# Eight layers on one Trainium2 chip: issuing the key copies of the last attention in another order

## The chip, the cores and the metric

The kernel runs on the eight cores of one Trainium2 chip. Each core works on two of the sixteen batches, alone; no core waits for another. The time is device microseconds (us) of the slowest core, and the median of several executions is compared. A core has TensorE (PE: matrix products, which land in PSUM), VectorE (DVE), ScalarE (ACT), GpSimd (POOL) and SyncE (SP). Here SP computes nothing: it issues the DMA transfers, in the order of its program, and it can wait on a semaphore between two of them.

## What is computed

The reference chains eight layers over x (16 batches of 56 tokens, 128 features): an attention over the 1500 context rows of the batch, or over the tokens, alternates with a feed-forward layer. The change touches the seventh, the last attention. Its core, cut short:

```python
q = (q_input @ W_Q + b_Q).reshape(B, LQ, 16, 8).transpose(0, 2, 1, 3)
k = (kv_input @ W_K + b_K).reshape(B, LK, 16, 8).transpose(0, 2, 1, 3)
v = (kv_input @ W_V + b_V).reshape(B, LK, 16, 8).transpose(0, 2, 1, 3)
sim = jnp.einsum('bhqd,bhkd->bhqk', q, k) / jnp.sqrt(8.0)
sim = jnp.where(key_padding_mask[:, None, None, :], neg_inf, sim)
out = jnp.einsum('bhqk,bhkd->bhqd', softmax(sim), v)   # then @ W_O + b_O
```

There are 16 heads of 8 features, 56 queries and 1500 keys a batch. The layer before it (a small feed-forward) and the layer after it (eight experts) follow the reference in the same way.

## The kernel before

The program is a sequence of blocks. In a block each engine runs its own list of instructions, with semaphores between them; at the end of a block all five engines meet, and only then does the next block begin. Two blocks matter here. `combine_heads` ends the attention before, runs the small feed-forward layer, and beside it prepares the last attention for the first of the core's two batches. `attend_sets` is the last attention itself.

**Keys in two parts.** Products in single precision are made of parts: the keys of a batch are a high part (`kh`, written by ScalarE from PSUM, line 2443, three pieces of 500 keys) and a low part (`kl`, what is left, written by VectorE, line 2450, three pieces). Both lie as 128 features by 1500 keys. The scores are made a set of four heads at a time, so the 32 features of a set have to stand on partitions 0 to 31, again on 32 to 63 (both high) and on 64 to 95 (low). [...] Row 96 of `KS` gets the mask (`remap_mask`, line 2420). Each set has its own semaphore, which is full when its three copies have landed.

**Who waits for them.** In `attend_sets` a loop runs over eight groups, a set of a batch each. For a group TensorE makes six pieces of scores (line 2579; 112 query rows by 500 keys), and VectorE takes the largest of each piece (line 2817). TensorE then turns the maxima (line 2611), VectorE writes them beside the queries (line 2825), TensorE makes the scores again with the maxima taken off (line 2599), ScalarE takes the exponential (line 2718), and TensorE weighs the values (line 2625). Three places in PSUM hold scores, so a piece of the next group has to wait until a place has been reduced. TensorE fills some gaps with products that nobody reads (line 116).

**The second batch.** Its keys are projected between the scores of the first three groups (line 2426). The two parts lie in the same `kh` and `kl`, so ScalarE must not write the first piece before all copies of the first batch have been read out. It waits for the semaphores of all four sets:

```python
if b > 0 and i == 0:
    for g in range(SETS):
        act.wait_ge(s.ks_in[b - 1][g], 16 * 3)
```

Behind ScalarE's piece stands VectorE's (`low_keys`), which in VectorE's list comes between the maxima of the third and the fourth piece of scores. When the second batch's parts are there, SP copies them as well.

**The order on SP.** In `combine_heads` SP issues five loads (`load_sets`), then the copies of sets 0 and 1 and the mask; in `attend_sets` the copies of sets 2 and 3, four small loads of the output weights (line 2536), the second mask, and the twelve copies of the second batch.

Of the kernel before, what the change touches and what calls it, by code (L numbers as in the profile page):

```python
# [7 lines left out]
F32 = mybir.dt.float32  # L8
# [15 lines left out]
BANKS = 3  # L24
# [17 lines left out]
SETS = 4  # L42
# [178 lines left out]
class Kernel(Stack):  # L221
# [1864 lines left out]
    def combine_heads(self, b, heads, s):  # L2086
# [7 lines left out]
        with ExitStack() as ctx:  # L2094
# [12 lines left out]
            @block.sync  # L2107
            def _(sp):
                self.load_sets(sp, s)
                self.remap_keys(sp, s, 0, range(2))  # L2110

            @block.gpsimd
            def _(g):
# [287 lines left out]
        sp.dma_start(s.cT[1][:, :], t["ctxT"][LATER[1]]).then_inc(s.ct_in, 16)  # L2401


    def remap_keys(self, sp, s, b, sets):
        sp.wait_ge(s.kh_in, BANKS * b + BANKS)
        for g in sets:
            for r in range(2):
                sp.dma_start(s.KS[b][32 * r:32 * r + 32, g, :].bitcast(F32),
                             s.kh[32 * g:32 * g + 32, :].bitcast(F32)).then_inc(s.ks_in[b][g], 16)
            if g == 0:  # L2410
                sp.wait_ge(s.kl_in, BANKS * b + BANKS)
            sp.dma_start(s.KS[b][64:96, g, :].bitcast(F32),
                         s.kl[32 * g:32 * g + 32, :].bitcast(F32)).then_inc(s.ks_in[b][g], 16)
            if g == 1 and b == 0:
                self.remap_mask(sp, s, b)


    def remap_mask(self, sp, s, b):
# [42 lines left out]
    def attend_sets(self, s3):  # L2461
# [10 lines left out]
        with ExitStack() as ctx:  # L2472
# [58 lines left out]

            @block.sync
            def _(sp):
                self.remap_keys(sp, s3, 0, range(2, SETS))
                for h in range(SETS):
                    sp.dma_start(WOS[QUAD * h:QUAD * h + 8, :, :], self.t["L3_xattn_W_O"].rearrange(
                        "(g h j) d -> h j g d", g=SETS, h=SETS)[h]).then_inc(wos_in, 16)
                self.remap_mask(sp, s3, 1)
                self.remap_keys(sp, s3, 1, range(SETS))
                sp.wait_ge(wos_in, 16 * SETS)  # L2540

            @block.tensor
# [402 lines left out]
```

## Time and profile before

| | us |
|---|---|
| time, median of 3 executions (lowest, highest) | 512.23 (509.85, 513.03) |
| time of the profiled execution | 511.18 |
| its longest core, core 3, from the first to the last instruction | 509.4 |
| the other seven cores | 504.7 to 508.6 |
| busy on core 3: TensorE, VectorE, ScalarE | 456.7, 358.6, 259.6 |
| end of the profile's chain that ended last, as far back as it goes | from 481.41 |
| `combine_heads`, then `attend_sets`, on core 3 | from about 393.5, from 415.2 |

The profiled execution's time is 1.8 us more than the span of its longest core. Unless another core is named, all rows are of core 3. A span is the time from the first to the last instruction, and the rows of a timeline count from its start. The mean granted clock of TensorE was 0.977 to 0.989 of full speed over the cores.

### The profile page before, as it was taken

What the parts mean: (1) busy time and instruction counts of PE and PEld (TensorE: products, weight loads), DVE (VectorE), ACT (ScalarE), POOL (GpSimd) and SP (SyncE); (2) the same over time, 40 slices, a digit from 0 to 9 for tenths busy, and PEclk for the clock granted to TensorE, in tenths of its full rate; (3) what the DMA queues carried; (4) which work ended last, traced back from release to release, by engine and by line L of the source; (5) the groups of instructions that cost most, each with busy time, mean ns of one, the idle gap of its engine ahead of it and who ended that gap; (6) DMA issues with size and microseconds to landing.
All of it is one profiled execution on the core that took longest, in us unless ns stands there. A gap on an engine that the chain in (4) does not pass through costs nothing. (4 is left out here: it accounts for less than half of the span.)

```text
span 509.4 us, 10102 instructions; the slowest of 8 cores (504.7 to 509.4 us)
## 1 busy us (share of the span) xinstructions
PE 456.7 (90%) x3913; PEld 389.8 (77%) x3913; DVE 358.6 (70%) x892; ACT 259.6 (51%) x489; POOL 91.5 (18%) x125
## 2 busy tenths in 40 slices
PE   4988999999997799998889988899999986999894
PEld 4786879999786376797776977799998774777784
DVE  4359599996585768835768855888885645878345
ACT  2248778884413255544257924676453612555252
POOL 3024334520002000000022031451100422000110
PEclk9999999999999989999989999999999998999998
DMA  4133479999450679985100013186000451620000
GB/s 98 21 85 84 116 232 204 278 259 215 102 121 3 212 214 247 188 191 141 30 1 1 1 62 81 34 228 187 1 1 2 113 114 35 135 51 3 3 2 5
DMA packets 59886, 52.22 MB, mean 103 GB/s; under 512 B 9636, under 2 KB 53294, under 8 KB 59838
## 3 DMA queue, kind: packets, MB, share of 16 engines
q1 hardware_dynamic: 59306, 51.32, 40.9%
q8 instruction: 31, 0.51, 0.4%
q10 hardware_dynamic: 532, 0.26, 0.2%
q14 instruction: 17, 0.14, 0.1%
HBM read 46.72 MB, written 0.09 MB: 92 GB/s over the span
## 5 line engine op out<-in xcount | busy, mean ns | idle before, releaser
L116 PE MATMUL PS<-all_ident 128*128 128x128 f32 x626 | 85.0, 289 | 10.3 <-PEq L231 6.1
L116 PEld LDWEIGHTS PS<-all_ident 128*128 128x128 f32 x626 | 79.6, 203 | 12.5 <-issue 11.6
L869 DVE TENSOR_TENSOR l0f_hl<-l_P,l0f_hh 128x448 fp32r<-128x448 f32 x64 | 46.3, 771 | 6.6 <-ACT l0f_hh L812 6.0
L804 ACT ACTIVATE l_P<-PS,l_P 128x448 f32<-128x448 f32 x64 | 40.3, 640 | 13.1 <-PE PS L738 13.1
L2017 ACT CAST l2att_PT<-PS 125x512 fp32r<-125x512 f32 x42 | 21.9, 595 | 29.7 <-PE PS L1949 29.7
L2817 DVE TENSOR_REDUCE l3att_parts<-PS 112x1 f32<-112x500 f32 x48 | 30.2, 670 | 6.4 <-PE PS L2579 5.9
L812 ACT CAST l0f_hh<-l_P 128x448 fp32r<-128x448 f32 x64 | 34.6, 569 | 0.0
L2057 DVE TENSOR_REDUCE l2att_neg<-PS 128x1 f32<-128x1500 f32 x14 | 24.1, 1719 | 10.2 <-PE PS L1942 10.2
L1179 ACT ACTIVATE l_P<-l_P,l1c_small 128x500 f32<-128x500 f32 x24 | 16.8, 702 | 25.4 <-DVE l1c_small L1229 25.4
L2063 DVE TENSOR_TENSOR l2att_PT<-PS,l2att_PT 125x512 fp32r<-125x512 f32 x42 | 26.3, 680 | 2.4 <-ACT l2att_PT L2017 2.4
L753 PE MATMUL PS<-l0f_hh,l_cTs 128*128 128x448 f32 x64 | 24.1, 377 | 1.2 <-DVE l0f_hl L869 1.2
L736 PE MATMUL PS<-l_cTs 128*128 128x448 f32 x64 | 23.7, 370 | 1.6 <-ACT l_P L804 1.5
L832 POOL CAST l_cTs<-l0f_w 128x512 fp32r<-128x512 f32 x16 | 12.2, 764 | 64.4 <-PE PS L755 33.9
L755 PE MATMUL PS<-l0f_hh,l_cTs 128*128 128x448 f32 x64 | 23.5, 367 | 0.0
L754 PE MATMUL PS<-l0f_hl,l_cTs 128*128 128x448 f32 x64 | 23.5, 367 | 0.0
L737 PE MATMUL PS<-l_cTs 128*128 128x448 f32 x64 | 23.3, 365 | 0.0
L738 PE MATMUL PS<-l_cTs 128*128 128x448 f32 x64 | 23.3, 364 | 0.0
L2026 ACT ACTIVATE l_P<-PS,l2att_neg 128x1500 f32<-128x1500 f32 x14 | 21.5, 1538 | 3.3 <-DVE l2att_neg L2057 3.3
L834 POOL TENSOR_TENSOR l_cTs<-l0f_w,l_cTs 128x512 fp32r<-128x512 f32 x16 | 22.7, 1419 | 1.3
L1949 PEld LDWEIGHTS PS<-all_ident,l_P 128*125 128x125 f32 x168 | 20.2, 187 | 3.0 <-DVE l_P L2071 2.2
L1949 PE MATMUL PS<-all_ident,l_P 128*125 128x128 f32 x168 | 20.9, 274 | 1.2 <-DVE l_P L2071 1.2
L1986 PE MATMUL PS<-l2att_PT,l_cc 125*128 125x256 f32 x72 | 21.3, 296 | 0.2 <-issue 0.2
(589 smaller groups left out, 1146.4 us busy)
## 6 DMA issues: line engine op xcount, KB each, us to landing
all_stock<-in_ctxT SPq DMA_DIRECT2D x12, 750.0 KB, 7.6
l0f_w<-in_L_ffn_W SPq DMA_DIRECT2D x16, 256.0 KB, 4.1
all_stock<-in_L_ffn_w SPq DMA_DIRECT2D x16, 256.0 KB
l_spare<-in_ctx SPq DMA_DIRECT2D x6, 672.0 KB
l0f_GB<-l0f_gates SPq DMA_DIRECT2D x8, 448.0 KB, 7.1
l_cT<-in_ctxT SPq DMA_DIRECT2D x4, 750.0 KB, 7.1
l_W<-in_ctx SPq DMA_DIRECT2D x4, 672.0 KB
l_QC<-in_ctxT SPq DMA_DIRECT2D x2, 750.0 KB, 10.8
```

The lines of the kernel that those rows point to most:

```text
L116: pe.matmul(self.PS[:, bank, 0:128], self.ident[:, :], self.ident[:, :], start=True, stop=True)
L736: pe.matmul(h, w1h[s][:, cols], tokens(XTh, half), start=True, stop=False)
L753: pe.matmul(y, w2h[s][:, cols], hh[:, half, c, :], start=(c == 0), stop=False)
L754: pe.matmul(y, w2h[s][:, cols], hl[:, half, c, :], start=False, stop=False)
L755: mm = pe.matmul(y, w2l[s][:, cols], hh[:, half, c, :], start=False, stop=(c == FCHUNKS - 1))
L804: act.activation(hf[i % RING], PS[:, c, 0:HALF_TOK], ACT.Gelu, bias=b1[:, e, c:c + 1]).then_inc(h_in, 1)
L812: act.copy(hh[:, half, c, :], hf[i % RING]).then_inc(hh_in, 1)
L869: v.tensor_tensor(hl[:, half, c, :], hf[i % RING], hh[:, half, c, :], ALU.subtract).then_inc(hl_in, 1)
L1949: mm = pe.transpose(PS[0:CHUNK, 3 * s1 + g, 128 * j:128 * j + 128], P[s1][:, at:at + CHUNK], ident[:, :])
L2057: v.tensor_reduce(neg[:, s:s + 1], E, XY_AXES, ALU.max, negate=True).then_inc(top_in, 1)
L2063: v.tensor_tensor(PT[:, 4 * g:4 * g + 4, at, 1, :], PS[0:CHUNK, 3 * s1 + g, :].rearrange("k (c r) -> k c r", r=128), PT[:, 4 * g:4 * g + 4 ...
L2817: v.tensor_reduce(parts[:, u % 2, half, i:i + 1], PS[0:HROWS, PLACES[p], 0:BANK_KEYS], X_AXIS, ALU.max, negate=True).then_inc(top_in, 1)
```

## The change

SP's copies of the first batch all move into `combine_heads`. It waits for the high parts, issues the six high copies of sets 0, 1 and 2, waits for the low parts, issues the low copy of set 0, the two high copies of set 3, the low copy of set 1, the mask, and the low copies of sets 2 and 3. In `attend_sets` six copies fewer stand ahead of the output weights. The helper is split in two; the copies of the second batch keep their order.

```diff
             def _(sp):
                 self.load_sets(sp, s)
-                self.remap_keys(sp, s, 0, range(2))
+                sp.wait_ge(s.kh_in, BANKS)
+                for g in range(SETS):
+                    self.remap_high(sp, s, 0, g)
+                    if g == 2:
+                        sp.wait_ge(s.kl_in, BANKS)
+                        self.remap_low(sp, s, 0, 0)
+                for g in range(1, SETS):
+                    self.remap_low(sp, s, 0, g)
+                    if g == 1:
+                        self.remap_mask(sp, s, 0)
...
-    def remap_keys(self, sp, s, b, sets):
...
+    def remap_high(self, sp, s, b, g):
+        for r in range(2):
+            sp.dma_start(s.KS[b][32 * r:32 * r + 32, g, :].bitcast(F32),
+                         s.kh[32 * g:32 * g + 32, :].bitcast(F32)).then_inc(s.ks_in[b][g], 16)
+
+
+    def remap_low(self, sp, s, b, g):
+        sp.dma_start(s.KS[b][64:96, g, :].bitcast(F32),
+                     s.kl[32 * g:32 * g + 32, :].bitcast(F32)).then_inc(s.ks_in[b][g], 16)
...
             def _(sp):
-                self.remap_keys(sp, s3, 0, range(2, SETS))
                 for h in range(SETS):
                     sp.dma_start(WOS[QUAD * h:QUAD * h + 8, :, :], self.t["L3_xattn_W_O"].rearrange(
                         "(g h j) d -> h j g d", g=SETS, h=SETS)[h]).then_inc(wos_in, 16)
                 self.remap_mask(sp, s3, 1)
-                self.remap_keys(sp, s3, 1, range(SETS))
+                sp.wait_ge(s3.kh_in, 2 * BANKS)
+                for g in range(SETS):
+                    self.remap_high(sp, s3, 1, g)
+                    if g == 0:
+                        sp.wait_ge(s3.kl_in, 2 * BANKS)
+                    self.remap_low(sp, s3, 1, g)
                 sp.wait_ge(wos_in, 16 * SETS)
```

No other engine's list changes. On SP, from its last load in `combine_heads` (`l_P` from `in_ctxT`) to the end of the first batch's copies in `attend_sets`, there stood before (`UNCONDITIONAL_BRANCH` marks the end of a block and the start of the next):

```order
L2401 DMA l_P<-in_ctxT 128x1500
L2408 DMA l3att_KS<-l3att_kh 32x1500 x2
L2412 DMA l3att_KS<-l3att_kl 32x1500
L2408 DMA l3att_KS<-l3att_kh 32x1500 x2
L2412 DMA l3att_KS<-l3att_kl 32x1500
L2420 DMA l3att_KS<-l_P 1x4x1500
L2094 UNCONDITIONAL_BRANCH
L2532 UNCONDITIONAL_BRANCH
L2408 DMA l3att_KS<-l3att_kh 32x1500 x2
L2412 DMA l3att_KS<-l3att_kl 32x1500
L2408 DMA l3att_KS<-l3att_kh 32x1500 x2
L2412 DMA l3att_KS<-l3att_kl 32x1500
```

At the same place there stands now, up to the second mask in `attend_sets` (the lines are those of the changed kernel):

```order
L2410 DMA l_P<-in_ctxT 128x1500
L2415 DMA l3att_KS<-l3att_kh 32x1500 x6
L2420 DMA l3att_KS<-l3att_kl 32x1500
L2415 DMA l3att_KS<-l3att_kh 32x1500 x2
L2420 DMA l3att_KS<-l3att_kl 32x1500
L2426 DMA l3att_KS<-l_P 1x4x1500
L2420 DMA l3att_KS<-l3att_kl 32x1500 x2
L2094 UNCONDITIONAL_BRANCH
L2538 UNCONDITIONAL_BRANCH
L2541 DMA l3att_WOS<-in_L_xattn_W_O 8x4x128 x4
L2426 DMA l_cTs<-l_P 1x4x1500
```

All twelve copies and the mask now stand ahead of the branch; the low copy of set 0 is the seventh copy instead of the third, the mask has ten copies ahead of it instead of six, and behind the branch the output weights come first.

## Rows read from the trace of the kernel before

**Rows 1.** Timeline of ACT: start, duration, operation, [idle before, releaser].
```profile
423.84 0.68 ACT L2443 ACTIVATE l3att_kh<-PS,all_X 128x500 fp32r<-128x500 f32 x1 [5.54 <-DMA l3att_KS<-l3att_kl]
...
431.68 1.29 ACT L2718 ACTIVATE l_QC<-PS 125x1344 f32<-125x1344 f32 x1 [0.20 <-PE PS L2599]
```

**Rows 2.** Timeline of DVE, same columns.
```profile
418.78 1.85 DVE L2817 TENSOR_REDUCE l3att_parts<-PS 112x1 f32<-112x500 f32 x3 [0.61 <-PE PS L2579]
424.55 0.74 DVE L2450 SCALAR_TENSOR_TENSOR l3att_kl<-PS,all_X,l3att_kh 128x500 fp32r<-128x500 f32 x1 [3.92 <-ACT l3att_kh L2443]
...
427.33 0.16 DVE L2848 TENSOR_TENSOR l3att_negs<-l3att_negm,l3att_negs 112x2 fp32r<-112x2 f32 x1
```

**Rows 3.** Timeline of PE, first three groups of the last attention.
```profile
419.03 1.00 PE L2426 MATMUL PS<-l_P,all_XN 128*128 128x500 f32 x2
...
421.21 1.28 PE L116 MATMUL PS<-all_ident 128*128 128x128 f32 x10
426.02 1.20 PE L2579 MATMUL PS<-l3att_KS,l3att_QB 97*112 97x500 f32 x2 [3.52 <-DVE l3att_parts L2817]
427.01 1.91 PE L116 MATMUL PS<-all_ident 128*128 128x128 f32 x8
428.71 0.58 PE L2611 MATMUL PS<-all_ident,l3att_negs 112*3 112x112 f32 x2
...
429.51 1.25 PE L2426 MATMUL PS<-l_P,all_XN 128*128 128x500 f32 x2
...
434.51 0.35 PE L2611 MATMUL PS<-all_ident,l3att_negs 112*3 112x112 f32 x2
...
434.94 1.00 PE L2426 MATMUL PS<-l_P,all_XN 128*128 128x500 f32 x2
```

**Rows 4.** Windows: length, busy (count) of PE, PEld, DVE, ACT, POOL, PEclk, DMA share, GB/s.
```profile
423.00:424.00 1.00, 0.00 (x0) 0.00 (x0) 0.00 (x0) 0.16 (x1) 0.03 (x1) 1.00 0.15 41
...
427.00:428.00 1.00, 1.00 (x6) 0.99 (x5) 0.93 (x5) 0.00 (x0) 0.00 (x0) 0.50 0.00 0
...
430.00:431.00 1.00, 1.00 (x5) 0.54 (x4) 1.00 (x2) 0.20 (x1) 0.00 (x0) 0.99 0.00 0
```

**Rows 5.** Timeline of SP: start and duration of an issue; both batches' copies.
```profile
401.77 1.20 SPq L2408 DMA_DIRECT2D l3att_KS<-l3att_kh  x2
405.81 0.51 SPq L2412 DMA_DIRECT2D l3att_KS<-l3att_kl  x1
...
408.26 0.87 SPq L2420 DMA_DIRECT2D l3att_KS<-l_P  x1
...
418.61 0.98 SPq L2412 DMA_DIRECT2D l3att_KS<-l3att_kl  x1
...
436.68 1.17 SPq L2408 DMA_DIRECT2D l_cTs<-l3att_kh  x2
...
445.72 0.94 SPq L2412 DMA_DIRECT2D l_cTs<-l3att_kl  x1
```

**Rows 6.** Line L2412, low copies of both batches: from issue to landing.
```profile
DMA to landing us min/median/max: 2.6/3.9/5.0
```

**Rows 7.** Timelines of cores 2 and 4: first key product, first exponential.
```profile
416.11 1.00 PE L2426 MATMUL PS<-l_P,all_XN 128*128 128x500 f32 x2
428.21 1.29 ACT L2718 ACTIVATE l_QC<-PS 125x1344 f32<-125x1344 f32 x1 [0.20 <-PE PS L2599]
...
417.24 1.00 PE L2426 MATMUL PS<-l_P,all_XN 128*128 128x500 f32 x2
431.18 1.29 ACT L2718 ACTIVATE l_QC<-PS 125x1344 f32<-125x1344 f32 x1 [0.76 <-PE PS L2599]
```

**Rows 8.** Last DVE row of combine_heads, core 3; then core 1's, and its first copies.
```profile
414.35 0.35 DVE L211 TENSOR_SCALAR all_XN<-all_X,l2m_mv,l2m_rstd 128x128 f32<-128x128 f32 x1
...
412.51 0.35 DVE L211 TENSOR_SCALAR all_XN<-all_X,l2m_mv,l2m_rstd 128x128 f32<-128x128 f32 x1
...
401.56 1.20 SPq L2408 DMA_DIRECT2D l3att_KS<-l3att_kh  x2
```

More of the change, by code:

```diff
@@ L2401, in load_sets @@
         sp.dma_start(s.cT[1][:, :], t["ctxT"][LATER[1]]).then_inc(s.ct_in, 16)
-    def remap_keys(self, sp, s, b, sets):
[L2405 to L2415, printed above, removed]
+    def remap_high(self, sp, s, b, g):
[5 more added lines that the diff above has]
+                     s.kl[32 * g:32 * g + 32, :].bitcast(F32)).then_inc(s.ks_in[b][g], 16)
     def remap_mask(self, sp, s, b):
```

## The prediction

> **What bounds the kernel now.** I read three views. The chain of work that ended last reaches back no further than 481.41 us, the layer behind the last attention, so it does not say what bounds the stage of the change, and I read that stage's timelines engine by engine. On ScalarE [rows 1], look at the bracket of the first row: before writing the second batch's first piece of high keys at 423.84 it stood 5.54 us, released by the landing of a low key copy. On VectorE [rows 2], three maxima of the first group's scores run from 418.78, end at about 420.63, and then it stands 3.92 us behind ScalarE, until 424.55. On TensorE [rows 3], the filler products end at 421.21 + 1.28 = 422.49, and the next scores start at 426.02, after 3.52 us behind VectorE's maxima. So one DMA holds ScalarE, that holds VectorE, and that holds TensorE; no engine has other work meanwhile. The windows [rows 4] add the fourth thing: TensorE does nothing at 423 to 424, is granted 0.50 (the 1.2 GHz level) at 427 to 428, when it works again, and 0.99 (2.4 GHz) only at 430 to 431.
>
> The DMA is the last of the twelve copies. SP issued it at 418.61 [rows 5] and ScalarE went on at 423.84, 5.2 later; the slowest low copy took 5.0 from issue to landing [rows 6].
>
> **The change, part by part.** It adds and removes no transfer. Six copies are issued ahead of the block's end instead of behind it, and the mask and the low copy of set 0 are moved back in the queue.
>
> *When the copies are through.* The rows of before don't show twelve copies and a mask in one go for the first batch, but they show the second batch's twelve: first issue at 436.68, last at 445.72 for 0.94 [rows 5], so 9.98 us of issuing, and with 5.0 for the last landing [rows 6] 14.0 us in all. In the changed kernel the first issue stays at 401.77 (it waits for ScalarE). The seventh copy is the first that needs the low parts. By the twelve's pace, 0.83 each, its turn is at about 406.8, and the low parts were there for the issue at 405.81, so that wait costs nothing. The mask adds 0.87. SP is then free at 401.77 + 9.98 + 0.87 = 412.6, and the last copy lands at about 401.77 + 14.0 + 0.9 = 416.7. ScalarE needs it when the first key product of the second batch is done, at 419.03 + 1.00 = 420.03 [rows 3]. Margin 3.3 us, so the 5.54 goes and that product is late next.
>
> *Term 1, the wait.* ScalarE starts at 420.07 instead of 423.84: 3.77. VectorE's low part moves with it, from 424.55 to 420.78, as VectorE was free at 420.63. Everything VectorE does in the first group behind it moves by 3.77: the maxima's correction (427.33 + 0.16) is written at 423.72. TensorE's next scores would move from 426.02 to 422.25, but its fillers hold it to 422.49; I take 422.45.
>
> *Term 2, the fillers at half clock.* Ahead of turning the maxima TensorE runs four fillers, eight rows: 1.91 at 1.2 GHz, while ten rows took 1.28 at 2.4 GHz [rows 3], so eight take about 1.0. As TensorE no longer stands, the clock has no reason to fall. The two score pieces of that group then start at 422.45 and 422.75 (the second waits for a maximum), the fillers run to 423.9, and the maxima are turned at 423.9 instead of 428.71: 4.8 in all, 1.0 more than term 1.
>
> *Term 3, the rest at half clock.* From the turning to the next key product there are 0.80 us at 1.2 GHz (428.71 to 429.51) and 0.43 at 2.4 GHz (434.51 to 434.94), and the product takes 1.25 against 1.00 [rows 3]: 0.37 + 0.25 = 0.6. At 430 to 431 the clock is back, so nothing more. Lower end 0, if the clock falls all the same; upper end 0.6, which I take, for these rows are the same instructions two groups apart.
>
> Sum for core 3: 3.77 + 1.0 + 0.6 = 5.4. The first exponential [rows 1] comes at 426.3 instead of 431.68. From the first key product (419.03) to it that is 12.65 before and 7.25 after. The shortest and longest such stretch of the eight cores are cores 2 and 4 [rows 7]: 428.21 - 416.11 = 12.10 and 431.18 - 417.24 = 13.94, so they gain 4.85 and 6.7. Core 3 stays the longest: 509.4 - 5.4 = 504.0, while core 4 had 508.6.
>
> *The block's end.* SP had nothing to do there; now it is free at 412.6, and VectorE, the last engine, ends at 414.35 + 0.35 = 414.70 on core 3 [rows 8]. On core 1 it is 401.56 + 10.85 = 412.41 against 412.51 + 0.35 = 412.86: a margin of only 0.45. A pace slower than the second batch's would make SP the last engine there. From below nothing, from above, with each of 13 issues at 0.98, the longest single issue of [rows 5], 401.56 + 12.74 = 414.30 and 1.4 us on such a core; I take 0.2.
>
> *What is behind.* The output weights and the second mask go out earlier, with nobody waiting. The second batch's copies move with their keys. The experts' weights were loaded long before the stage.
>
> *A rule against it.* Row first: the copy issued at 418.61, behind five others, released ScalarE after 5.2, twice the shortest landing, 2.6 [rows 5, 6]; copies queue. The Trainium skill, "DMA: Bandwidth & Descriptors", section on queues, rings and completion order, says that a DMA engine takes descriptors in ring order, and that a completion increment lands only after every earlier write of that engine. [...]
>
> **Forecast:** 5.4 - 0.2 = 5.2 us gained. Of the profiled execution's 511.18 that leaves 506.0; this execution lies 1.05 below the median of the three, so I predict 512.23 - 5.2 = **507.0**.
>
> **The rivals.**
>
> *A, only the wait goes* (10%). TensorE's clock falls for another reason, terms 2 and 3 don't come, 3.8 gained: 508.4. Against it: it was at full clock through the stall itself and fell behind it [rows 4].
>
> *B, SP becomes the last at the block's end* (8%) on most cores, and 1.4 of the 5.4 is given back: 508.2. It decides from an issue pace of 0.87 on (0.45 over 13 issues more than 0.83).
>
> *E, the gain is lost later* (10%): the earlier start moves one stretch at half clock into another stage, at the price of terms 2 and 3, 1.6: 508.6. For it: with such stretches the clock can fall wherever TensorE stands [rows 4]. Against: the order of TensorE's work is unchanged, and every later wait keeps its place in it.
>
> *C, the queue holds up the first scores* (3%), the one on the slower side. Place: SP's queue in `combine_heads`. The first maximum is read at 418.78 [rows 2], and its scores need the low copy of set 0, now seventh, and the mask, now eleventh. At the second batch's pace all is landed by 416.7. It begins to cost at 1.14 times that time, and turns the gain into a loss at about 1.5 times. At twice the time, 401.77 + 29.8 = 431.6, the scores are 12.8 late, and the time 512.23 - 5.2 + 12.8 = 520. Against it: of four sets' low copies in either batch none took over 5.0 to land [rows 6].
>
> *D, it does not do what it says* (4%): ScalarE waits for something that stood hidden behind that copy. Then 512.2. The release named in [rows 1] is the landing itself, and the key product was done 3.8 us before.
>
> That leaves 65% for the forecast.
>
> **Range and chances.** The low end is core 4's gain taken off the profiled execution, 511.18 - 6.7 = 504.5. The high end takes in A, B and E and a gain of half the forecast, 512.23 - 2.6 = 509.6; the executions of before alone differ by 3.2. So 504.5 to 509.6. About 1%, 5.1 us, is what a measurement of this kernel can tell from no change, and the forecast stands right on it. Faster by over 1% needs 5.1 or more: core gains between 4.85 and 6.7 give that to three quarters of the 65%, 0.48. A, B, D, E and the rest of the forecast are within 1%: 0.49. Slower by over 1% is C: 0.03.
>
> **What would show it.** Right: ScalarE's first row of the second batch waits for the key product, not for a DMA, and starts within 0.1 us of that product's end; VectorE's low part follows its third maximum within 0.3 us; the granted clock is 1.00 through the first two groups; from first key product to first exponential 7.2 to 7.5 us on every core; SP meets the block's end before VectorE. Wrong: a DMA is still named before that row; a window of half clock in the second group (A) or in a new place (E); SP named as the engine that ended `combine_heads` (B); the first scores released by the mask's landing (C).

## The result, and the profile after

The changed kernel took 503.97 us (median of 4 executions, 503.08 to 507.08) beside 512.63 for the kernel before (4 executions, 509.85 to 514.54): a ratio of 0.9853, interval 0.9819 to 0.9888. Timed again later against other executions of before, it took 504.55 beside 510.12, a ratio of 0.990, interval 0.9863 to 0.9937. Some executions, of before as of the other kernels, show two or more cores at a lower mean granted clock (0.81 to 0.94, where the others have 0.97 and more), and those executions are left out of all times and ratios here.

Line numbers moved with the change: the key product is L2432, the high keys L2449, the low keys L2456, the scores L2589, the turning of the maxima L2621, the exponential L2728, the copies L2415 and L2420, the mask L2426. All rows of after are of core 5 (span 501.3, the longest together with core 7). First ScalarE's timeline, which answers to [rows 1] (start, duration, operation, idle before and its releaser):

```profile
417.27 0.68 ACT L2449 ACTIVATE l3att_kh<-PS,all_X 128x500 fp32r<-128x500 f32 x1 [1.86 <-PE PS L2432]
...
423.49 1.29 ACT L2728 ACTIVATE l_QC<-PS 125x1344 f32<-125x1344 f32 x1 [0.20 <-PE PS L2609]
```

The bracket of the first row no longer names a copy but the key product on TensorE, and 5.54 has become 1.86. All eight cores say the same, with 1.85 or 1.86. VectorE and TensorE, as in [rows 2, 3]:

```profile
415.89 1.85 DVE L2827 TENSOR_REDUCE l3att_parts<-PS 112x1 f32<-112x500 f32 x3 [0.61 <-PE PS L2589]
417.98 0.74 DVE L2456 SCALAR_TENSOR_TENSOR l3att_kl<-PS,all_X,l3att_kh 128x500 fp32r<-128x500 f32 x1 [0.24 <-ACT l3att_kh L2449]
```

```profile
416.14 1.00 PE L2432 MATMUL PS<-l_P,all_XN 128*128 128x500 f32 x2
...
418.33 1.28 PE L116 MATMUL PS<-all_ident 128*128 128x128 f32 x10
419.45 0.98 PE L2589 MATMUL PS<-l3att_KS,l3att_QB 97*112 97x500 f32 x2
420.26 1.05 PE L116 MATMUL PS<-all_ident 128*128 128x128 f32 x8
421.15 0.36 PE L2621 MATMUL PS<-all_ident,l3att_negs 112*3 112x112 f32 x2
```

VectorE's 3.92 behind ScalarE are 0.24, TensorE has no bracket at all between fillers and scores, and the eight filler rows take 1.05 instead of 1.91. The windows of 1 us around the place (columns as in [rows 4]) show why:

```profile
419.00:420.00 1.00, 0.95 (x8) 0.65 (x6) 1.00 (x3) 0.00 (x0) 0.92 (x2) 1.00 0.00 0
...
421.00:422.00 1.00, 1.00 (x8) 0.70 (x8) 0.94 (x3) 0.00 (x0) 0.00 (x0) 1.00 0.00 0
```

The granted clock is 1.00 where before it was 0.50 [rows 4], and it is 1.00 through the first two groups on all eight cores. From the first key product to the first exponential it is now 423.49 - 416.14 = 7.35, and 7.34 or 7.35 on every core; before it was 12.10 to 13.94, 12.55 on the mean core. That is 5.2 us. The other stretches stand still: from the start of `combine_heads` to that of `attend_sets` 20.00 on all cores (before 20.00 on seven, 21.63 on core 3), from there to the key product 3.79 both times, and from the exponential to the end 77.75 against 77.72.

SP's timeline and VectorE's last row of `combine_heads`, answering to [rows 5, 8]. A copy takes 32 rows of 1500 numbers, 187.5 KB, from `kh` or `kl` to its place in `KS`, which the rows call `l_cTs` for the second batch:

```profile
400.50 4.52 SPq L2415 DMA_DIRECT2D l3att_KS<-l3att_kh  x6
405.07 0.61 SPq L2420 DMA_DIRECT2D l3att_KS<-l3att_kl  x1
...
407.93 0.73 SPq L2426 DMA_DIRECT2D l3att_KS<-l_P  x1
408.71 1.15 SPq L2420 DMA_DIRECT2D l3att_KS<-l3att_kl  x2
```

```profile
411.45 0.35 DVE L211 TENSOR_SCALAR all_XN<-all_X,l2m_mv,l2m_rstd 128x128 f32<-128x128 f32 x1
```

SP is through at 408.71 + 1.15 = 409.86 and VectorE at 411.80: SP meets the block's end 1.9 us early here, 1.7 to 2.1 on the eight cores.

### The profile page after: what moved, and what is told of

It reads as the page before. It is cut to its first block and busy times, and to the rows that moved or that the text cites. A ratio compares the mean times of both kernels' runs of the same rounds, so it can differ in the third digit from the quotient of the medians.

```text
span 501.3 us, 10102 instructions; the slowest of 8 cores (498.9 to 501.3 us)
## 1 busy us (share of the span) xinstructions
PE 453.4 (90%) x3913; PEld 384.8 (77%) x3913; DVE 359.3 (72%) x892; ACT 259.6 (52%) x489; POOL 92.0 (18%) x125
## 5 line engine op out<-in xcount | busy, mean ns | idle before, releaser
L116 PE MATMUL PS<-all_ident 128*128 128x128 f32 x626 | 81.7, 282 | 10.1 <-PEq L231 5.9
L116 PEld LDWEIGHTS PS<-all_ident 128*128 128x128 f32 x626 | 76.4, 196 | 12.2 <-issue 11.2
L2017 ACT CAST l2att_PT<-PS 125x512 fp32r<-125x512 f32 x42 | 21.9, 594 | 29.7 <-PE PS L1949 29.7
L736 PE MATMUL PS<-l_cTs 128*128 128x448 f32 x64 | 24.2, 379 | 0.1
L738 PE MATMUL PS<-l_cTs 128*128 128x448 f32 x64 | 23.9, 373 | 0.0
L737 PE MATMUL PS<-l_cTs 128*128 128x448 f32 x64 | 23.9, 373 | 0.0
L1986 PE MATMUL PS<-l2att_PT,l_cc 125*128 125x256 f32 x72 | 21.3, 296 | 0.2 <-issue 0.2
```

The costliest lines, as they stand in the source:

```text
L116: pe.matmul(self.PS[:, bank, 0:128], self.ident[:, :], self.ident[:, :], start=True, stop=True)
L736: pe.matmul(h, w1h[s][:, cols], tokens(XTh, half), start=True, stop=False)
L737: pe.matmul(h, w1h[s][:, cols], tokens(XTl, half), start=False, stop=False)
L738: pe.matmul(h, w1l[s][:, cols], tokens(XTh, half), start=False, stop=True).then_inc(h_ps, 1)
```

## The experiments

All times, against the kernel before on the same chip. The ratios and intervals are those on record; the quotients of the medians beside them differ by up to 0.2%. "Mean core" is the mean span of all cores over the counted executions, "key to exp" the stretch from the first key product to the first exponential of the profiled execution, mean core (for the filled stall, cores 2 to 7).

| kernel | us (executions) | before beside it | ratio, 95% interval | mean core (before) | key to exp |
|---|---|---|---|---|---|
| changed | 503.97 (4) | 512.63 (4) | 0.9853, 0.9819 to 0.9888 | 500.8 | 7.35 |
| own buffers | 504.90 (8) | 510.07 (15) | 0.9908, 0.9883 to 0.9934 | 500.5 (505.9) | 7.26 |
| filled stall | 508.00 (7) | 510.07 (15) | 0.9962, 0.993 to 0.9994 | 503.9 (505.9) | 10.83 |
| early, old order | 506.64 (9) | 510.07 (15) | 0.9925, 0.9892 to 0.9959 | 502.0 (505.9) | 7.35 |
| last set late | 505.55 (2) | 510.07 (15) | none | 501.4 (505.9) | 7.35 |
| changed, again | 504.55 (5) | 510.12 (11) | 0.990, 0.9863 to 0.9937 | 500.7 (505.9) | 7.35 |
| weights first | 513.08 (1) | 510.12 (11) | none | 507.5 (505.9) | 14.18 |
| keys ahead | 505.31 (5) | 510.12 (11) | 0.9909, 0.9882 to 0.9937 | 500.1 (505.9) | see below |
| keys ahead, filled | 503.56 (6) | 510.88 (11) | 0.9863, 0.9825 to 0.9901 | 499.7 (505.5) | see below |

### Own buffers: the wait taken away without moving a copy

The order of before stays on every queue; the second batch's two key parts are written to buffers of their own, so ScalarE has nothing to wait for.

```diff
-        if b > 0 and i == 0:
-            for g in range(SETS):
-                act.wait_ge(s.ks_in[b - 1][g], 16 * 3)
-        act.activation(s.kh[:, BANK_KEYS * i:BANK_KEYS * i + BANK_KEYS], ...
+        act.activation(s.kh[b][:, BANK_KEYS * i:BANK_KEYS * i + BANK_KEYS], ...
```

> The copies stay in the old places and order, but the second batch's high and low keys get buffers of their own, so ScalarE has no copy to wait for. Theory (the whole gain is that one wait and the half clock behind it): from the first key product of the second batch to the first exponential 7.35 us on every core, as in the changed kernel (12.1 to 13.9 before), granted clock 1.00 through the first two groups, time 0.985 to 0.990 of before. Rival (moving six copies out of the attention block helps in itself, by a shorter queue there): more than 7.7 us in that stretch, and clearly less gain than the changed kernel.

ScalarE's timeline on core 3 (`l_cT` is the buffer that now takes the second batch's high keys):

```profile
422.01 0.68 ACT L2441 ACTIVATE l_cT<-PS,all_X 128x500 fp32r<-128x500 f32 x1 [1.78 <-PE PS L2427]
...
428.23 1.29 ACT L2716 ACTIVATE l_QC<-PS 125x1344 f32<-125x1344 f32 x1 [0.20 <-PE PS L2597]
```

The key product starts at 420.97 there, so the stretch is 7.26, and 7.26 or 7.27 on all cores, 0.09 less than in the changed kernel. The mean core falls by 5.4 us. So the wait is the whole cause: the copies may stay behind the block's end, and the gain is there.

### Filled stall: how much of it is TensorE's clock

TensorE gets 26 more filler rows in the stall; the wait remains.

```diff
                     if n == 1:
-                        self.keep_busy(pe, 3, 5)
+                        self.keep_busy(pe, 3, 18)
```

> The old order, but 18 filler products instead of 5 behind the first group's scores, so that TensorE works through the wait. Theory (the wait costs 3.8 us and the half clock behind it 1.6): ScalarE still waits 5.1 to 5.7 for the last copy, the clock stays at 1.00, and the stretch from the first key product to the first exponential takes about 11.0 us (10.6 to 11.3) instead of 12.1 to 13.9: time 0.996 to 0.998 of before. Rival (the clock is no part of it, VectorE alone sets the pace): the stretch stays at 12.1 or more.

Cores 2 to 7 count here. TensorE and ScalarE on core 4:

```profile
416.13 4.18 PE L116 MATMUL PS<-all_ident 128*128 128x128 f32 x36
420.92 0.97 PE L2579 MATMUL PS<-l3att_KS,l3att_QB 97*112 97x500 f32 x2 [0.61 <-DVE l3att_parts L2817]
421.73 1.05 PE L116 MATMUL PS<-all_ident 128*128 128x128 f32 x8
```

```profile
418.74 0.68 ACT L2443 ACTIVATE l3att_kh<-PS,all_X 128x500 fp32r<-128x500 f32 x1 [5.54 <-DMA l3att_KS<-l3att_kl]
```

ScalarE waits 5.54 as before, but the eight filler rows behind the stall take 1.05 and not 1.91, and the granted clock stays at 1.00 on these six cores. Key product to exponential is 10.42 to 11.03, 10.83 on the mean of these cores. That splits the 5.2 us: 12.55 - 10.83 = 1.7 is the half clock behind the stall, and 10.83 - 7.35 = 3.5 the stall itself (cores 2 to 7 alone had 12.59 before, which changes neither figure by 0.1).

### Early, old order: is it the place or the order of the copies?

All twelve copies in `combine_heads`, but as before: for each set two high copies, then its low one, the mask behind set 1.

```diff
+                sp.wait_ge(s.kh_in, BANKS)
+                for g in range(SETS):
+                    self.remap_high(sp, s, 0, g)
+                    if g == 0:
+                        sp.wait_ge(s.kl_in, BANKS)
+                    self.remap_low(sp, s, 0, g)
+                    if g == 1:
+                        self.remap_mask(sp, s, 0)
```

> All twelve copies in the block that combines the heads, as in the changed kernel, but in the old order: two high and one low copy of each set in turn. Theory (only the landing of the last of the twelve counts, against the first key product): the stretch from key product to exponential is 7.35 us again and the time is that of the changed kernel, within 0.3%. Rival (the order with the high copies first matters, since SP stands for the low parts): SP stands until the low parts are there, the last copy lands up to 2.5 us later, still over 1 us before it is needed; if it were needed, 8 to 9 us in the stretch.

The stretch is 7.35 again, but something is given back ahead of it. Core 4: SP's last copy, VectorE's last row, and TensorE's first row of `attend_sets`:

```profile
401.31 1.21 SPq L2413 DMA_DIRECT2D l3att_KS<-l3att_kh  x2
405.35 0.51 SPq L2418 DMA_DIRECT2D l3att_KS<-l3att_kl  x1
...
413.34 0.98 SPq L2418 DMA_DIRECT2D l3att_KS<-l3att_kl  x1
```

```profile
412.26 0.35 DVE L211 TENSOR_SCALAR all_XN<-all_X,l2m_mv,l2m_rstd 128x128 f32<-128x128 f32 x1
```

```profile
415.02 0.30 PE L2552 MATMUL PS<-all_ident,all_XN 128*128 128x128 f32 x1 [2.72 <-PEq L2094]
```

After two copies SP stands from 402.52 to 405.35 for the low parts. It ends at 414.32, VectorE at 412.61, and TensorE stands 2.72 in front of the new block (0.85 in the changed kernel on core 5). From `combine_heads` to `attend_sets` it is now 21.3 to 21.9 on all cores, 1.5 more on the mean. On seven of them SP is the last, 1.3 to 1.7 behind VectorE. Core 2 is another case: there SP is done at 413.66 and VectorE only at 413.93, and the block's 21.6 us go with a granted clock of 0.50 inside it, at 406 to 408. On cores 0, 4, 5 and 6 the way to the key product also takes 4.65 to 5.19 instead of 3.79; the windows of core 4 show the granted clock at half there:

```profile
417.00:418.00 1.00, 1.00 (x7) 1.00 (x6) 0.41 (x2) 0.32 (x2) 0.84 (x2) 0.50 0.15 42
```

So rival B of the prediction is real, and the order of the copies decides it: with six high copies ahead, SP issues while it would otherwise stand. Over the executions the mean core gains 3.9 instead of 5.2. The expectation counted SP's pause but not the end of the block, and missed it.

### Last set late: does one set have to move at all?

Sets 0 to 2 are copied in `combine_heads` in the old order, set 3 at the start of `attend_sets`.

```diff
-                self.remap_keys(sp, s, 0, range(2))
+                for g in range(SETS - 1):
...
-                self.remap_keys(sp, s3, 0, range(2, SETS))
+                self.remap_high(sp, s3, 0, SETS - 1)
+                self.remap_low(sp, s3, 0, SETS - 1)
```

> As the kernel before, but sets 0 to 2 are copied in the block that combines the heads and only set 3 at the start of the attention block. Theory: three copies issued from the block's start land 4.4 to 5.0 us after it, the key product ends 4.8 after it, so ScalarE waits at most 0.3 us for a copy and the stretch takes 7.35 to 7.7 us; time as the changed kernel within 0.3%. Rival (any copy left in the block costs its full landing on top): 9 us or more in the stretch.

SP's timeline on core 4:

```profile
405.77 1.61 SPq L2413 DMA_DIRECT2D l3att_KS<-l3att_kh  x2
407.43 1.02 SPq L2418 DMA_DIRECT2D l3att_KS<-l3att_kl  x1
410.16 1.14 SPq L2413 DMA_DIRECT2D l3att_KS<-l3att_kh  x2
411.35 0.59 SPq L2418 DMA_DIRECT2D l3att_KS<-l3att_kl  x1
```

ScalarE waits 1.85 for the key product on every core, the stretch is 7.34 to 7.36, and the block takes 20.00. Three copies behind the block's end still land in time, since the last is issued 1.1 us after the start of `attend_sets` at 410.21, and not 3.4 us after it as in [rows 5]. Only two executions count, so its time proves nothing; its trace shows the same gain as the changed kernel's.

### Changed, again: where the rest of the 8.7 us came from

The first measurement gave 512.63 - 503.97 = 8.7 us, the traces only 5.2.

> The changed kernel once more, timed against the kernel before in more executions, to tell two readings of the 1.5% of the first measurement apart. Theory: the change is worth the 5.2 us between the first key product of the second batch and the first exponential (12.55 before, 7.35 after, mean of eight cores) and nothing else; what the first measurement showed beyond that is the scatter of earlier stages (combine_heads began at 392.83 on the mean core before and at 391.27 after, in code that is the same). Then the ratio is 0.988 to 0.991, as the kernel with own buffers gave (0.9908). Rival: the order of the copies is worth 2 to 3 us more somewhere else; then the ratio is again about 0.985 and lies below that of the kernel with own buffers. Either way: 7.3 to 7.4 us from key product to exponential, and 20.0 us from the start of combine_heads to the start of attend_sets.

The ratio is 0.990, and the mean core is 505.9 before and 500.7 after, 5.3 us. The profiled executions of the first measurement exaggerate: their longest cores differ by 509.4 - 501.3 = 8.1, of which 5.3 stands in the stretch, 1.3 in an earlier start of `combine_heads` (393.61 on core 3, 392.34 on core 5, in code that is the same), and 1.6 inside `combine_heads` (0.1 goes the other way behind the exponential). There the windows of core 3 before show this:

```profile
407.00:408.00 1.00, 1.00 (x7) 1.00 (x6) 0.96 (x3) 0.48 (x2) 1.00 (x1) 0.50 1.05 228
```

A busy TensorE at half clock, 21.63 us for the block. The same 21.6 stands on single cores of other kernels (core 3 of the filled stall, core 2 of the last one below), so it isn't the change that took it away. Over many executions the slowest core gains a little more than the mean one: the mean of the longest spans falls from 508.9 to 503.1, 5.8 us. The remaining 2 to 3 us of the first measurement lie on the side of before, 512.63 there and 510.07 to 510.88 in the later ones; whether that was the chip or chance is not settled.

### Weights first: the dose

The four loads of the output weights stand ahead of the copies of sets 2 and 3 in the kernel before.

```diff
             def _(sp):
-                self.remap_keys(sp, s3, 0, range(2, SETS))
                 for h in range(SETS):
...
+                self.remap_keys(sp, s3, 0, range(2, SETS))
                 self.remap_mask(sp, s3, 1)
```

> The kernel before, with the four small loads of the output weights issued ahead of the copies of sets 2 and 3 instead of behind them: four issues of some 0.4 to 0.6 us more stand ahead of the last copy, so it lands 1.6 to 2.4 us later. Theory (the last landing holds ScalarE, and through it VectorE and TensorE): ScalarE's wait before the second batch's first high key piece grows from 5.5 to 7.1 to 7.9 us, and key product to exponential from 12.55 to 14.2 to 15.0 on the mean core; the time grows by about 2 us. Rival (the stage is bound by something else beside that wait, such as TensorE's half clock alone): the wait grows, but key product to exponential stays within 0.5 us of 12.55.

SP and ScalarE on core 0, where `attend_sets` starts at 410.60, and a window behind the stall:

```profile
410.55 1.34 SPq L2535 DMA_DIRECT2D l3att_WOS<-in_L_xattn_W_O  x4
...
415.67 0.70 SPq L2412 DMA_DIRECT2D l3att_KS<-l3att_kl  x1
```

```profile
420.02 0.68 ACT L2443 ACTIVATE l3att_kh<-PS,all_X 128x500 fp32r<-128x500 f32 x1 [6.36 <-DMA l3att_KS<-l3att_kl]
```

```profile
427.00:428.00 1.00, 1.00 (x3) 0.50 (x2) 0.25 (x1) 0.35 (x1) 0.00 (x0) 0.50 0.00 0
```

The last copy is issued 5.07 after the start of `attend_sets` (3.37 on core 3 before), 1.7 later. But ScalarE's wait grew only from 5.39 to 6.46 on the mean core, less than the 7.1 expected, because ScalarE went on 4.35 after this copy's issue, and 5.23 after it on core 3 before. Key product to exponential grew by 1.6 to 14.18 (14.2 was the expectation's lower end): 1.1 of it is the wait, 0.5 comes behind it, with the clock still at 0.50 at 427 to 428 here, 7 to 8 us after ScalarE went on; on core 3 before it was back at 430 to 431, 6 to 7 us after [rows 4]. The direction is the theory's; the wait grew by 1.07, two thirds of the least that was expected. Only one execution stands behind this, so its time (513.08) is left aside and its trace alone is read.

### Keys ahead, and keys ahead with fillers: a step further

With buffers of their own, the second batch's key products needn't wait for the first scores. TensorE makes them at the end of `combine_heads` in place of ten fillers, and two of the three low pieces leave the groups in which VectorE is the bound.

```diff
-                self.keep_busy(pe, 4, 10)
+                for i in range(BANKS):
...
+                    self.project_keys(pe, s, 1, i, AHEAD[i])
...
+                for i in range(2):
+                    self.high_keys(act, s, 1, i, AHEAD[i])
```

> The changed kernel's copies, and the second batch's keys in buffers of their own, so that all three key products of the second batch move out of the first three groups: TensorE makes them in the tail of combine_heads in place of ten fillers, ScalarE writes two high pieces there and the third at the start of attend_sets, VectorE writes two low pieces in combine_heads and one in the first group. Theory (with the wait gone, the first groups are bound by VectorE's maxima and by TensorE's products in turn): each of groups two and three gets shorter by the 0.66 us of a low key piece on VectorE or by the 1.0 us of a key product's two rows on TensorE, 1.3 to 2 us in all, so the ratio is about 0.985 and the kernel beats the changed one by 0.25 to 0.4%. Rival: the two low pieces lengthen the tail of combine_heads, where VectorE is the last engine, by as much as they save (combine_heads to attend_sets grows from 20.0 to 21 or more), and the time equals that of the changed kernel.

One thing in this text is wrong: VectorE's two low pieces stand at the start of `attend_sets`, not in `combine_heads`, so the rival's price could not arise (20.00 on cores 2 to 7).

Cores 2 to 7 count in this profile. From the start of `attend_sets` to the first exponential it takes 10.31 to 10.33 on them instead of 11.15, but the time is that of the changed kernel. Cores 3 and 5 need 78.8 from the exponential to the end, the other four 77.4. Windows of 2 us on core 3:

```profile
420.00:422.00 2.00, 1.34 (x8) 0.73 (x7) 2.00 (x5) 1.29 (x1) 0.48 (x1) 1.00 0.99 237
...
424.00:426.00 2.00, 1.68 (x9) 1.68 (x9) 1.57 (x3) 0.27 (x1) 0.00 (x0) 0.63 0.97 198
426.00:428.00 2.00, 2.00 (x10) 1.90 (x9) 0.68 (x1) 0.66 (x2) 0.00 (x0) 0.52 0.25 54
```

TensorE, without the second and third key product, is busy 1.34 of 2 us at 420 to 422, and from 424 on it is granted 0.63 and 0.52. On core 5 the clock falls in the same way, from 427 to 431. On cores 2, 4, 6 and 7 it stays at 1.00, though TensorE has no more to do there (core 6: 1.33 of 2 us at 424 to 426); so the missing work alone does not decide it. That the products had done double duty as fillers is what the next kernel asks; it puts six filler rows in each of their two places:

```diff
+                    if 1 <= n < BANKS:
+                        self.keep_busy(pe, SIDE, 3)
```

> The kernel with the key products made ahead, and six filler rows on TensorE in groups two and three where the second and third key product stood. Theory (in the kernel without them four cores fell to the 0.50 clock in the third group and lost 1.4 us between first exponential and end, since the moved products had also been what kept TensorE at work there): the granted clock stays at 1.00 from 410 to 430 us on all cores, start of attend_sets to first exponential stays at 10.3 to 10.6 us (11.1 in the changed kernel), and first exponential to end is 77.4 to 77.8 on all cores instead of 77.4 on four and 78.8 on four; the ratio is 0.987 to 0.989, about 0.2% under the changed kernel. Rival (the clock fell for another reason): some cores still show 78.8, and the ratio stays near 0.991.

The four cores of this text are two too many: the fall to 0.50 stands on cores 3 and 5 alone; core 7 had 77.45, and core 0 is not counted.

TensorE and a window on core 3:

```profile
420.87 0.83 PE L116 MATMUL PS<-all_ident 128*128 128x128 f32 x6
```

```profile
424.00:426.00 2.00, 2.00 (x15) 1.75 (x16) 1.48 (x6) 1.08 (x1) 0.00 (x0) 1.00 1.04 213
```

The clock is 1.00 from 410 to 430 and it takes 77.3 to 77.5 from exponential to end, on all eight cores. Without the fillers two of six cores had fallen, so eight of eight speak for the theory without proving it. To the exponential it is 10.65, so the fillers cost 0.3 of what was won. From `attend_sets` to the end that is 88.05 against 88.90 in the changed kernel: 0.85 us less, and no core of the one reaches a core of the other. The ratio to before, 0.9863 (0.9825 to 0.9901), overlaps with both of the changed kernel: the traces show the 0.85, the times can't tell it from nothing.

## Why the prediction was right, and where it was not

**The chain, confirmed.** A landing held ScalarE, it held VectorE, VectorE held TensorE, and TensorE's clock fell behind the stall. The own buffers take the first link away and get all of it.

**Terms 1 to 3.** Predicted 3.77 + 1.0 + 0.6 = 5.4 on core 3 and 7.25 us left. Measured: 12.65 - 7.35 = 5.30. From the key product to ScalarE's start it was 423.84 - 419.03 = 4.81 and is 417.27 - 416.14 = 1.13, so term 1 is 3.68; the piece starts 0.13 after the product's end, not within 0.1. The maxima are turned 421.15 - 416.14 = 5.01 after the key product instead of 428.71 - 419.03 = 9.68, so 4.67 earlier, which is 0.99 more than term 1: term 2 came as predicted, 0.86 of it in the fillers (1.91 - 1.05) and the rest in the scores ahead of them (1.20 and now 0.98). What is left, 5.30 - 4.67 = 0.63, is term 3. The filled stall puts terms 2 and 3 together at 1.7, where the sum had 1.6. Cores 2 and 4 gained 4.75 and 6.6 (4.85 and 6.7 predicted); core 4's stretch was the longer before, as ScalarE waited 5.61 there and 5.11 on core 2, and as the granted clock stood at 0.50 from 424 to 430 and on core 2 only from 423 to 426.

**The block's end, mis-sized.** The prediction took off 0.2 for a margin of 0.45 on core 1; it costs nothing, with a margin of at least 1.7. This step failed in SP's time for thirteen issues: 10.85 from the pace of the second batch's copies, measured 9.36 on core 5 (400.50 to 409.86) and 9.2 to 9.6 on the eight cores. The pace came from rows with the order high, high, low; no run shows whether the order is why it was too slow. The mechanism was rightly feared, since in that order, with SP's pause for the low parts in front, SP does become the last engine on seven of eight cores.

**The landing.** Predicted 15.0 us after the first issue. Measured at most 409.3 + 4.5 (the last low copy's issue and the slowest landing of line L2420 on this core) = 413.8, 13.3 after; on core 0 the last low copy took 5.9 to land, and it was 14.9 after. All are ahead of the key product.

**A rule against it.** The mask was issued behind ten copies, and the first scores, at 415.40 on core 5, had no wait in front of them; all twelve copies were down by then, and rival C did not come. The Trainium skill's rule ("DMA: Bandwidth & Descriptors", queues, rings and completion order) speaks of each DMA engine by itself: an increment lands only after the earlier writes of that engine. It therefore puts the mask behind the ten copies only on the engines that carry the mask; no run here shows it at work.

**The time.** Predicted 507.0, in a range from 504.5; measured 503.97, half a microsecond below its low end. The gain was right (5.2 predicted, 5.2 in the traces, 5.3 on the mean core over the executions of the later measurement), in part by luck: the sum was made for core 3, where 5.4 was predicted and 5.30 came, and the 0.2 taken off for the block's end was not lost. The step that failed is the base. The gain was subtracted from 512.23, the median of three executions, and the medians of 11 to 15 later ones are 510.07 to 510.88. That is about 2.1 of the 3.0 us missed. The rest is small: the later medians differ by 510.12 - 504.55 = 5.6, 0.4 more than predicted, and the changed kernel's first median lies 0.6 below its later one. Why the first executions of before took longer stays open. Within 1% or over it was left open at 0.49 to 0.48; the first ratio, 1.5% with an interval from 1.1%, says over, the second, 1.0% (0.6 to 1.4%), stands on the line.

**The rivals.** A falls, for terms 2 and 3 came. E does not happen in the changed kernel (77.75 against 77.72 behind the exponential); a stretch at half clock in a later stage did come on two cores of the keys made ahead, where TensorE's work was moved. D falls with the release that is now named.

## What to carry to other kernels

When a DMA holds one engine and two others stand behind it, price the stall with the clock behind it: here 3.5 us of standing brought 1.7 us of half-speed work. Before moving issues across a meeting point of all engines, add up the issuing engine's time there with its own waits, and put first what can be issued first. And take the base of a predicted time from more than three executions: the gain read from core 3's rows was good to 0.1 us, the median it was taken from lay 2 above the later ones.

## What the runs showed that was not expected

**Copies within the on-chip memory.** While the twelve copies run, the 16 DMA engines are fully busy and move some 200 to 240 GB/s. Windows of core 5 of the changed kernel:

```profile
402.00:404.00 2.00, 1.44 (x8) 1.06 (x9) 1.93 (x7) 1.31 (x4) 1.32 (x1) 1.00 0.96 201
...
406.00:408.00 2.00, 2.00 (x20) 2.00 (x19) 1.26 (x4) 0.23 (x1) 0.75 (x1) 1.00 1.02 240
...
410.00:412.00 2.00, 1.50 (x14) 1.30 (x12) 1.56 (x9) 0.00 (x0) 0.00 (x0) 1.00 1.05 213
```

The Trainium skill ("SBUF — State Buffer") has 436 GB/s from SBUF to SBUF in its summary of rules for kernel authors. Its section "Door 1: The DMA port swizzle" has that figure for all 128 partitions, and an asymptote of about 218 GB/s for partitions 0 to 31. The 201 to 240 GB/s of these 32-row copies lie about the lower figure; no run here copies another number of rows. Low copies took 2.6 to 5.0 us from issue to landing [rows 6].

**The pace of issues isn't one number.** In the changed kernel copies cost SP 0.53 to 1.10 us each on core 5: 4.52 for six in a row, 1.15 for the last two; the last one in the old order took 0.98. No run settles what sets it.

**A half clock in `combine_heads`.** Core 3 of before ran a part of this block at 0.50, and so did single cores of three other kernels: core 3 of the filled stall, core 2 of the early copies in the old order, core 2 of the last experiment. Each time TensorE had had little to do a few us earlier: on core 3 of before it was busy 0.78 and 0.33 us in the windows from 402 to 404, and the clock fell in the one from 406 to 407. But core 5 of the same execution was busy 0.67 and 0.33 us in the same windows and stayed at 1.00. The half clock costs 1.6 us, as much as the clock's part of this change, and no run here settles what sets it off.
